# Vision block in fp32: two row blocks held in SBUF, normalized later and partly on ScalarE, in the prologue of the attention stage

**Trace summary.** How to read it: one execution, slowest core, us unless ns; L and a number is a source line. 1 busy time by engine, 2 the same in 40 slices (tenths; PEclk the granted TensorE clock), 3 DMA queues, 4 the chain that set the end, 5 groups by cost and what they waited for, 6 DMA issues and landing times.

```text
span 790.6 us, 16853 instructions
## 1 busy us (share of the span) xinstructions
PE 765.0 (97%) x5960; PEld 748.5 (95%) x5960; DVE 505.9 (64%) x1277; ACT 295.2 (37%) x569; POOL 255.8 (32%) x228
## 2 busy tenths in 40 slices
PE   6878999999999999998999999999999999999998
PEld 6868999999999999988999999999999999999997
DVE  6867777777778754599555555555555555555554
ACT  6544222222222236663433333333333333333332
POOL 5650220220242047534333333333333333333332
PEclk9989999999999999999999999999999999999999
DMA  7300010000003010002223323322332233222122
GB/s 258 143 27 2 28 28 1 27 27 0 0 0 108 2 41 1 1 1 87 67 102 101 90 73 101 101 101 65 104 105 107 61 105 101 101 90 71 62 62 102
DMA packets 25908, 52.37 MB, mean 66 GB/s; under 512 B 3344, under 2 KB 20624, under 8 KB 25872
## 3 DMA queue, kind: packets, MB, share of 16 engines
q1 hardware_dynamic: 25872, 51.90, 20.4%
HBM read 50.08 MB, written 1.81 MB: 66 GB/s over the span
## 4 chain that ended last, share of the span: by engine, by line
PE 88%; DVE 8%; ACT 1%; POOL 1%; issue 1%; DMA 1%; SPq 0%; DVEq 0%; ACTq 0%
PE bank L427 26%; PE bank L428 25%; PE bank L429 25%; PE bank L531 4%; PE bank L559 3%; PE bank L536 3%; PE bank L518 2%; DVE moving_parts L775 1%; DMA gated_heads<-in_w_tok 1%; PE bank L460 1%; DVE small L867 1%; POOL moving_parts L1433 1%; DVE router L1004 0%; DVE router L1016 0%; PE bank L468 0%
## 5 line engine op out<-in xcount | busy, mean ns | idle before, releaser
L1528 POOL TENSOR_TENSOR gated_heads<-gated_heads 128x392 f32<-128x392 f32 x128 | 132.3, 1034 | 274.8 <-ACT gated_heads L1349 273.9
L1102 DVE TENSOR_TENSOR gated_heads<-bank,gated_heads 128x392 f32<-128x392 f32 x136 | 76.7, 567 | 165.8 <-POOL gated_heads L1528 144.7
L427 PE MATMUL bank<-xn_hi,weights_even 128*128 128x392 f32 x416 | 147.1, 354 | 5.1 <-DVE gated_heads L1102 2.6
L428 PE MATMUL bank<-xn_hi,weights_even 128*128 128x392 f32 x416 | 143.5, 345 | 0.0
L429 PE MATMUL bank<-xn_lo,weights_even 128*128 128x392 f32 x416 | 142.7, 343 | 0.0
L427 PE MATMUL bank<-xn_hi,weights_odd 128*128 128x392 f32 x384 | 134.0, 349 | 0.0
L428 PE MATMUL bank<-xn_hi,weights_odd 128*128 128x392 f32 x384 | 130.8, 341 | 0.0
L429 PE MATMUL bank<-xn_lo,weights_odd 128*128 128x392 f32 x384 | 130.1, 339 | 0.0
L1349 ACT ACTIVATE gated_heads<-bank 128x392 f32<-128x392 f32 x136 | 67.5, 500 | 166.6 <-PE bank L429 166.5
L1354 ACT ACTIVATE moving_parts<-gated_heads 128x392 fp32r<-128x392 f32 x136 | 71.6, 529 | 98.2 <-DVE gated_heads L1102 98.2
L427 PEld LDWEIGHTS bank<-xn_hi,weights_even 128*128 128x128 f32 x416 | 79.3, 191 | 7.1 <-DVE gated_heads L1102 2.9
(11 more groups left out here) (154 smaller groups left out, 1384.9 us busy)
## 6 DMA issues: line engine op xcount, KB each, us to landing
gated_heads<-comb_dram SPq DMA_DIRECT2D x128, 196.0 KB, 3.3
weights_raw<-in_w_ffn SPq DMA_DIRECT2D x17, 768.0 KB, 5.7
weights_raw<-in_w_qkvg SPq DMA_DIRECT2D x8, 512.0 KB, 3.7
gated_heads<-in_patches SPq DMA_DIRECT2D x4, 588.0 KB, 6.5
gated_heads<-in_patches SPq DMA_DIRECT2D x4, 392.0 KB, 4.7
out_ch<-token_store SPq DMA_DIRECT2D x4, 392.0 KB, 2.3
weights_raw<-in_w_o SPq DMA_DIRECT2D x2, 512.0 KB, 5.7
gated_heads<-in_patches SPq DMA_DIRECT2D x4, 196.0 KB, 3.6
```

The source lines that it names most:

```text
L427: pe.matmul(dst, wl, xh, start=first, stop=False)
L428: pe.matmul(dst, wh, xh, start=False, stop=False)
L1102: dve.tensor_tensor(hidden[e], bank[2 * e + 1][:, 0:BT], silu_g[e] if shared else weighted[e], ALU.mult).then_inc(s_hidden_done, 1)
L1528: pool.tensor_tensor(weighted[e], silu_g[e], comb[b % 2][:, e * BT:(e + 1) * BT], ALU.mult).then_inc(s_weighted_done, 1)
```

**Starting point.**

| what | value |
|---|---|
| time, median of 3 runs | 793.4 us (793.07 to 794.28) |
| time of the profiled execution | 792.4 us |
| its span on the core | 790.6 us |
| PE busy | 765.0 us, 97% |
| DVE, ACT, POOL busy | 505.9, 295.2, 255.8 us |
| granted TensorE clock, mean | 0.993 |
| share of PE in the chain that ended last | 88% |

**Reference program.**

```python
h = patches @ W.T + b                      # [1568, 256], from 768 values each
z = layernorm(h)                           # _layernorm of the block
xn = layernorm(z) * gamma + beta           # the attention's own norm
Q, K, V = xn @ WQ.T + bQ, xn @ WK.T + bK, xn @ WV.T + bV
gate = silu(xn @ Wg.T + bg)
state = alpha * state + k (x) v;  o = q . state        # scan over the 49 tokens
h = h + (z + (o * gate) @ WO.T + bO)
h = h + experts(layernorm(h))
```

**Patch.**

- `h_rows`: blocks 2 and 3 (`b >= KEPT`) are read from SBUF, where ScalarE copies them (`keep_h`) from banks 2 and 3 and from banks 6 and 7. Their statistics stand behind the first scaling of keys and queries.
- Their z is written by ScalarE (`normalized`, with a new bias `z_bias`), not by VectorE.
- PE: `turn_h(3)` stands behind the K and Q projection of block 0, `turn_z(2)` behind the first scores, and `turn_z(3)` inside the first turn of the loop, now peeled, just ahead of the K projection of block 3.
- VectorE clears `gate` and `q_dec` ahead of the first patch split. ScalarE makes all six high parts of block 2 ahead of `root(0)` and three of block 3 ahead of `affine(0)`. GpSimd makes the low part of block 1 ahead of the split of weight chunk 1.

```diff
--- before.py
+++ after.py
@@ -209,6 +209,7 @@
         res_bias = small[0:GT, 60:60 + GROUPS]
         bias_now = [small[:, 64:66], small[:, 66:68]]
         warm_in, warm_out = small[:, 68:69], small[:, 69:70]
+        z_bias = small[0:GT, 72:72 + GROUPS]
@@ -310,10 +311,12 @@
...
             return w[:, 0:cols], w[:, cols:2 * cols]
+        KEPT = 2
+
         def norm_bank(b):
-            return 4 if b == BLOCKS - 1 else 2
+            return 6 if b == BLOCKS - 1 else 2
         tok_hi, tok_lo = weight_parts(w_edge, KP * D)
@@ -471,9 +474,7 @@
...
             def turn_h(b):
                 pe.wait_ge(s_h_copied, 2 * (b + 1))
-                if b == BLOCKS - 1:
-                    pe.wait_ge(s_xn_read, 2 * (BLOCKS - 1))
-                elif b >= 1:
+                if 1 <= b <= KEPT:
                     pe.wait_ge(s_res_done, b)
                 turn_tokens(h_ch, s_h_turned, first_bank=norm_bank(b))
@@ -564,9 +565,11 @@
...
                 project(2 * q + n // BLOCKS, n % BLOCKS, STEPS * q + n, (n // BLOCKS) % 2, mats=mats)
-            def turn(q, last=False):
+            def turn(q, first=False, last=False):
                 for u in range(STEPS - 1 if last else STEPS):
                     it = STEPS * q + u
+                    if first and u == 1:
+                        pe.wait_ge(s_xn_read, 2 * BLOCKS)
                     score(it + 1, (u + 1) % 2)
                     ahead = STEPS - u if last else STEPS
@@ -574,6 +577,10 @@
...
                     if ahead > 2:
                         project_at(q, u + 2, (2, 3))
+                    if first and u == 0:
+                        pe.wait_ge(s_v_ready, 2)
+                        pe.wait_ge(s_og_done, 2)
+                        turn_z(BLOCKS - 1)
                     if ahead > 3:
                         project_at(q, u + 3, (0,))
@@ -581,21 +588,23 @@
...
             project(0, 0, 0, 0, first=True, mats=(0, 1))
+            turn_h(BLOCKS - 1)
+            pe.wait_ge(s_h_kept, 2)
+            project(0, 0, 0, 0, first=True, mats=(2, 3))
+            project(0, 1, 1, 0, mats=(0,))
+            pe.wait_ge(s_xn_read, 2 * KEPT)
+            turn_values(0, first=True)
+            pe.wait_ge(s_zeroed, 1)
+            pe.wait_ge(s_h_kept, 4)
+            score(0, 0, mixed=False)
+            pe.wait_ge(s_v_ready, 1)
             turn_z(BLOCKS - 2)
-            project(0, 1, 1, 0, mats=(0,))
-            pe.wait_ge(s_res_done, BLOCKS - 1)
-            project(0, 0, 0, 0, first=True, mats=(2, 3))
-            turn_h(BLOCKS - 1)
-            pe.wait_ge(s_zeroed, 1)
-            score(0, 0, mixed=False)
-            pe.wait_ge(s_h_kept, 2)
-            turn_values(0, first=True)
-            project(0, 1, 1, 0, mats=(1, 2, 3))
+            project(0, 1, 1, 0, mats=(1, 2))
+            pe.wait_ge(s_xn_read, 2 * (BLOCKS - 1))
             project(0, 2, 2, 0, mats=(0,))
-            pe.wait_ge(s_v_ready, 1)
-            turn_z(BLOCKS - 1)
-            pe.wait_ge(s_xn_read, 2 * BLOCKS)
-            with pe.Fori(0, CH // 2 - 1) as q:
+            project(0, 1, 1, 0, mats=(3,))
+            turn(0, first=True)
+            with pe.Fori(1, CH // 2 - 1) as q:
                 turn(q)
             turn(CH // 2 - 1, last=True)
@@ -776,10 +785,9 @@
...
             dve.memset(warm_in, 0.0).then_inc(s_warm, 1)
-            split_patches(0, range(KP))
-
             dve.memset(gate, 0.0).then_inc(s_og_done, 1)
             dve.memset(q_dec[:, :, :], 0.0).then_inc(s_zeroed, 1)
+            split_patches(0, range(KP))
             split_patches(1, range(0, KP, 2))
@@ -854,13 +862,13 @@
...
             def h_rows(b, g):
-                if b == BLOCKS - 1:
+                if b >= KEPT:
                     return res(b)[:, g * D:(g + 1) * D]
                 return two_banks(norm_bank(b), g)
             def statistics(b):
-                if b == BLOCKS - 1:
-                    dve.wait_ge(s_h_kept, 2)
+                if b >= KEPT:
+                    dve.wait_ge(s_h_kept, 2 * (b - KEPT + 1))
                 else:
                     dve.wait_ge(s_h_turned, b + 1)
@@ -884,12 +892,16 @@
...
                 dve.reciprocal(inv_std, sd).then_inc(s_rstd, 1)
                 dve.wait_ge(s_rstd, b + 1)
-                if b >= 1:
-                    dve.wait_ge(s_z_turned, b)
-                for g in range(GROUPS):
-                    ins = dve.tensor_scalar(z_tok[0:GT, g * D:(g + 1) * D], h_rows(b, g),
-                                            mv[:, g, 0:1], zscale[:, g:g + 1], ALU.subtract, ALU.mult)
-                ins.then_inc(s_z_done, 1)
+                if b >= KEPT:
+                    dve.scalar_tensor_tensor(out=z_bias, in0=mv[:, :, 0], scalar=-1.0, in1=zscale,
+                                             op0=ALU.mult, op1=ALU.mult)
+                else:
+                    if b >= 1:
+                        dve.wait_ge(s_z_turned, b)
+                    for g in range(GROUPS):
+                        ins = dve.tensor_scalar(z_tok[0:GT, g * D:(g + 1) * D], h_rows(b, g),
+                                                mv[:, g, 0:1], zscale[:, g:g + 1], ALU.subtract, ALU.mult)
+                    ins.then_inc(s_z_done, 1)
                 if b >= 1:
@@ -898,14 +910,12 @@
...
             fetch_biases(0, 0)
-            for b in range(BLOCKS - 1):
-                if b + 2 < BLOCKS:
-                    split_patches(b + 2, range(0, 4, 2))
+            for b in range(KEPT):
+                split_patches(b + 2, range(0, 4, 2))
                 statistics(b)
                 normalize(b)
-                if b + 2 < BLOCKS:
-                    split_patches(b + 2, range(4, KP, 2))
-                for j in ((0,), (1, 2), ())[b]:
+                split_patches(b + 2, range(4, KP, 2))
+                for j in ((0,), (1, 2))[b]:
                     tables(j)
@@ -976,11 +986,13 @@
...
             scale_keys(0, 0, 0)
             scale_queries(0, 0)
+            statistics(BLOCKS - 2)
+            normalize(BLOCKS - 2)
             scale_keys(0, 1, 1)
+            mask_scores(0)
             statistics(BLOCKS - 1)
-            mask_scores(0)
+            scale_queries(0, 1)
             normalize(BLOCKS - 1)
-            scale_queries(0, 1)
             with dve.Fori(0, CH // 2 - 1) as q:
                 turn(q)
@@ -1198,9 +1210,18 @@
...
                     rows = res(b)[:, g * D:(g + 1) * D]
                     src = bank[norm_bank(b) + g // 2][0:GT, (g % 2) * D:(g % 2 + 1) * D]
-                    ins = act.activation(rows, rows if b == BLOCKS - 1 else src,
+                    ins = act.activation(rows, rows if b >= KEPT else src,
                                          ACT.Identity, bias=res_bias[:, g:g + 1], scale=res_scale[:, g:g + 1])
                 ins.then_inc(s_res_done, 1)
+
+            def normalized(b):
+                act.wait_ge(s_res_scale, b + 1)
+                act.wait_ge(s_z_turned, b)
+                for g in range(GROUPS):
+                    cols = slice(g * D, (g + 1) * D)
+                    ins = act.activation(z_tok[0:GT, cols], res(b)[:, cols], ACT.Identity,
+                                         bias=z_bias[:, g:g + 1], scale=zscale[:, g:g + 1])
+                ins.then_inc(s_z_done, 1)
             def affine(b):
@@ -1236,27 +1257,37 @@
...
                                bias=bias_now[w][:, 1:2]).then_inc(s_gated, 1)
-            for b in range(BLOCKS - 1):
-                if b + 2 < BLOCKS:
-                    for k in range(3):
-                        split_patch(b + 2, k)
-                if b >= 1:
-                    affine(b - 1)
-                root(b)
-                if b + 2 < BLOCKS:
-                    for k in range(3, KP):
-                        split_patch(b + 2, k)
-                copy_h(b + 1)
-                residual(b)
-
-            affine(BLOCKS - 2)
+            for k in range(KP):
+                split_patch(2, k)
+            root(0)
+            copy_h(1)
+            residual(0)
+            for k in range(3):
+                split_patch(3, k)
+            affine(0)
+            for k in range(3, KP):
+                split_patch(3, k)
+            root(1)
+            copy_h(2)
+            residual(1)
+            copy_h(3)
+            keep_h(2)
+            affine(1)
             values(0, 0, 0)
-            keep_h(BLOCKS - 1)
+            keep_h(3)
             turned_values(0)
-            root(BLOCKS - 1)
+            root(2)
+            normalized(2)
+            affine(2)
+            values(0, 1, 0)
+            residual(2)
+            root(3)
             gates(0, 0)
-            affine(BLOCKS - 1)
-            residual(BLOCKS - 1)
+            normalized(3)
+            turned_values(1)
+            gates(1, 0)
+            affine(3)
+            residual(3)
             def turn(q, first=0):
@@ -1264,7 +1295,7 @@
...
                     turned_values(STEPS * q + u)
-            turn(0, first=1)
+            turn(0, first=2)
```

(3 more changed lines are left out.)

**Forecast.** The prediction took PE to bound the whole kernel. Its terms, 6 - 4.2 - 1.5, summed to about 0.3 us gained in the mean, 1.8 us if the clock holds; it forecast 792.0 us, range 788.3 to 795.8.

**Effect.** The edit cost 0.51% of the run time.

| what | before | after |
|---|---|---|
| time, median of 12 runs | 793.65 us (792.74 to 795.86) | 798.15 us (794.85 to 800.48) |
| ratio, 95% interval | | 1.0051 (1.004 to 1.0062) |
| time of the profiled execution | 792.4 us | 796.15 us |
| its span on the core | 790.6 us | 794.1 us |
| PE busy | 765.0 us | 766.4 us |

The kernel is slower by 4.5 us. The profiled execution of after lies 2 us under its median, so its trace shows 3.5 us of the loss (794.1 - 790.6).

The account below looks back on a forecast made before the run.

Parts of the forecast that it names:

- a lean to faster: Whole kernel against the kernel before: chances of 0.42 faster, 0.33 within 0.2% and 0.25 slower.
- the new wait: Inside the first turn, before block 3's K projection: PE idle about 4.2 us for affine copies, high part and low part.
- the gain set against it: Opening and prologue together: some 6 us to be gained from PE's idle time and lost clock ahead of the loop.
- Opening: Between two patch splits: VectorE's clearings leave the chain, which with earlier patch splits gains 1 to 1.5 us.
- Prologue: From 46 to 68 us: of 6.3 us PE idle and 3 us lost clock, 5 of 9.3 us go.
- Half clock behind the new wait: After the K projection's wait for block 3: clock falls with even odds, costing 3 us, 1.5 in the mean.
- the lean to a held clock: Behind the gap in the first turn: clock likely holds, PE being full a step before; net gain then 1.8 us.
- The strongest way to slower: Clock falls after the first turn's gap and the prologue gives back only 4 us: 793.4 + 7.2 - 4, about 796.5 us.

**Why the prediction was wrong.**

Predicted were 792.0 us, 788.3 to 795.8, with a lean to faster; measured were 798.15 us, 4.5 us slower, outside the range. The main cause of the loss is the new wait inside the first turn of the loop. Block 3 is turned back there and the next thing on PE is its K projection, which stands still for 4.19 us until ScalarE's affine and high part and GpSimd's low part are done. Turning block 3 back ahead of the loop, with its affine on ScalarE moved along and nothing else, brought the time from 4.5 us above the kernel before to 0.2 us above it (793.71 us). The prediction had this wait, and had priced it high enough (4.2 us, and 1.5 for the clock behind it). What failed is the gain set against it: 6 us in the prologue with the opening, where the kernel without the new wait gained nothing.

The 4.5 us can be walked in three steps, each a kernel that ran, by median against the kernel before: the opening alone -1.6 us; with the rows kept in SBUF and the rest of the reordering but block 3 turned back ahead of the loop +0.2, so this step cost 1.8 us; with block 3 turned back inside step 0 +4.5, so that placement cost 4.3 us.

- **Opening, 1 to 1.5 us to be gained: right in size.** The two clearings moved in front of the first patch split, with the new order of patch splits, gave 1.6 us by themselves (ratio 0.9979, 0.9969 to 0.9989). The path is less sure: in the trace of that kernel turning block 1 back came no earlier, and a changed clock gave and took about 1.5 us each further on.
- **Prologue, 5 us to be gained of 9.3 us of idle time and lost clock: the step that failed, and the largest error.** In the median it cost 1.8 us, though the intervals of the two kernels overlap a little (0.9969 to 0.9989 and 0.9978 to 1.0016). The waits for VectorE's normalization did go, and the scores of block 0 came at 48.4 us instead of 57.4. In their place came shorter ones: 2.20 us for ScalarE's z of block 2, 1.41 for GpSimd's low part, 2.02 for the first gate. From 46 to 68 us PE was idle for 6.4 us, where it had been idle for 6.3, and the mean clock was 0.84 as before. The lost clock had been taken as recoverable along with the idle time. It was not: with block 3 ahead of the loop the trace had half clock for 17 us at a stretch, and filling the waits with spare matmuls, which puts work in them and takes none away, made that kernel 3.8 us faster (+0.2 to -3.6). The unfilled kernel shows the same by itself: its three executions with a mean clock of 0.997 took 789.75 to 791.38 us, its seven with 0.987 to 0.991 took 793.32 to 795.8. Even with the waits filled, at full clock, the step gained 2.0 us over the opening alone, whose waits were not filled (-1.6 to -3.6), and not 5.
- **The new wait, 4.2 us: right in mechanism and size, 4.19 in the trace.** It was not all net, as later work moved in front: at full clock on both sides (all waits filled) the placement costs 2.8 us by the medians and 2.1 by the two spans (791.4 and 789.3): step 0 is 5.1 us longer and the prologue 3.0 us shorter.
- **Half clock behind the new wait, 3 us with even odds: the lean to a held clock was wrong, and the 3 us were too many.** PE had been full for most of a step before the wait, and its clock fell all the same: the matmuls behind it took 0.53 us, not 0.34. In the traces this cost 1.5 us (0.94 up to the first scores of step 1 and 0.58 behind them, against the kernel with this wait filled). Filling only this wait with 21 spare matmuls gave 1.8 us by the medians (+4.5 to +2.7), though these two intervals touch. With the 2.8 us above this makes 4.6, near the 4.3 of the placement; the two need not add up, as the kernel with block 3 ahead lost clock too.

"TensorE: Matmul & The Clock Gate" of the Trainium skill, in its Part 1, says that an idle engine is brought to 1.2 GHz and a busy one released to 2.4, and that where the change falls differs between runs of one kernel. The runs agree with the first (0.53 against 0.34 us for the same matmul); as to the second, the trace of after has half clock from 52.5 to 55.6 us behind the 2.20 us wait, and the trace with only the wait of step 0 filled, whose code is the same up to there, has full clock behind it.

The strongest way to slower had been named, 796.5 us, by a fallen clock and 4 us of gain in the prologue. The mechanism was the right one and the gain was still set too high.

What stays open: after's profiled execution took 796.15 us, 2 us under its median. About half of this goes with the clock: the seven executions with the profiled one's mean clock, 0.991, have a median of 797.21 us, and the five with 0.987 or 0.989 took 799.02 to 800.48. For the rest there is a candidate. In four traces of other kernels a 98x4 VectorE instruction was held for 1.5 to 2.4 us beside a GpSimd weight split, and their K projection of block 0 began at 42.5 to 43.8 us; in after's trace the two did not meet, and it began at 40.33. Moving the weight split away kept them apart, but GpSimd's low part of block 0 then took 4.76 us instead of 1.87, the K projection began at 42.44 all the same, and the median stayed at +4.5 us. So that run does not decide it.

**What to carry to other kernels.**

When work is deferred into a pipelined loop, look at the very next instruction of the bounding engine behind its new place: if it needs what the deferred work starts (here three instructions on ScalarE and one on GpSimd), the whole latency is exposed. Here one place earlier in program order hid most of it (a wait of 1.34 us was left); a later place was not tried. Count the engine's clock as a term of its own for every wait that is left, short ones included, and price it on the chip by filling the waits with spare matmuls: here filling them was worth 3.8 us, more than the 2.0 us that the reordering of the prologue gained at full clock. Look at the granted clock of every execution, not only of the profiled one, before a stretch of one trace is taken for the kernel. Test the parts of a compound change apart; the opening alone was a gain of 1.6 us that the rest covered up. And when a run is to remove one delay, look in its trace whether another has come in its place before its time is read as an answer.

**What the runs showed of the hardware.**

- PE can stay at half clock through work with short waits in it. Behind a wait of 2.20 us and with waits of 1.1, 1.4 and 1.3 us between its work PE was busy for 13.2 of 17 us and had clock 0.50 throughout; with these filled the same stretch had 1.00. It does not do so each time: of ten executions of the unfilled kernel three had a mean clock of 0.997 and took 789.75 to 791.38 us, and seven had 0.987 to 0.991 and took 793.32 to 795.8.
- Spare matmuls on the engine that bounds the kernel made it faster: 39 of them took 3.8 us off the kernel with block 3 ahead of the loop, 49 took 5.3 us off the changed kernel, though each adds 0.18 us of work.
- VectorE and GpSimd hold each other up on instructions that touch no common data. A 98x4 TENSOR_SCALAR took 2.40 us beside a 2.41 us GpSimd subtraction and 0.16 us without it; GpSimd's 128x784 subtraction took 4.76 us beside VectorE's copies into the tables and 1.87 us where it ran ahead of them. "GPSIMD Engine Reference" of the Trainium skill, under Key points, says that the two share their SBUF interfaces and contend when VectorE runs in a 2-port mode or has two SBUF inputs. The traces agree that they contend; they do not show which mode the instructions ran in.
